# One 64x64 tiling for every product of an attention loop, and PSUM as two rings of two banks

### What does this kernel compute?

```python
x = layernorm(swapaxes(groupnorm(x), -2, -3), ln_g, ln_b)      # 96 x 64 tokens x 64 channels
gate = sigmoid((x @ wg + bg).reshape(*shp, 8, 32))
q = (x @ wq).reshape(*shp, 8, 32) / sqrt(32)
k, v = (x @ wk), (x @ wv)                                      # reshaped alike
aff = einsum('brshc,brthc->brhst', q, k) + 1e9 * (mask - 1)
out = einsum('brhst,brthc->brshc', softmax(aff), v) * gate
return x_in + swapaxes(out.reshape(*shp, 256) @ wo + bo, -2, -3)
```

### What was edited?

Every product of the loop uses a 64x64 tile of the array. z and gate become fp32 products (no hi and lo parts), the transposes become fp32 products with the unit matrix, the output product is split over its rows into two banks, which DVE sums for two tiles at a time into SBUF and POOL adds to x. PSUM is two rings of two banks each, used in turn by the projections and by the turned scores, one pair for scores, and one pair for mix, back and out. The order within a slot and the slots of the fills change, and so do a few steps before the loop.

```diff
-SLOT_USES = [[[("v0", 0), ("v1", 0)], [], [("gate0", 0)]], [[], [("gate1", 0)], [("split", 1)]],
-             [[], [], [("z0", 1), ("z1", 1)]], [[], [("z2", 1), ("z3", 1)], []]]
...
-        wz = sb("wz", [P, 2, H * C], F32R)
+        wz = sb("wz", [P, H * C])
...
+        ring0, ring1, scores, work = ps("ring0", 2), ps("ring1", 2), ps("scores", 2), ps("work", 2)
+        RING = [ring0, ring1]
+        MIX, BACK = work[:, :, 0:HP * VW], work[:, :, HP * VW:HP * VW + P]
+        OUT = work[:, :, HP * VW + P:HP * VW + 2 * P]
...
+        FILLS = {"x": 0, "z0": 3, "z2": 5, "v": 7, "gate": 10}
+        def fills_of(k, last):
+            ahead = [] if last and k >= TPI - TPG else [[("x", 1)], [("z0", 1)], [("z2", 1)], [("v", 1)]][k % TPG]
+            return [(u, k // TPG + more) for u, more in ahead + ([("gate", 0)] if k % TPG == 0 else [])]
+        def turn_item(k):
+            return 9 * (k // TPG + 1) + 2 + 2 * (k % TPG)
...
 ACT, empty(u, it, n)
-                    nc.scalar.activation(xsplit[:], src[:], ACT.Copy).then_inc(hi_ready, 1)
-                    for r in range(2):
-                        rows = slice(r * C, r * C + LAST)
-                        if r == 1:
-                            act.wait_ge(split_ready, g + 1)
-                        copied = nc.scalar.activation(xt[rows, b, :], src[rows, :], ACT.Copy)
+                if u == "x":
+                    nc.scalar.activation(xz[:, b, :].rearrange("p (r c) -> p r c", r=2), src[:, :, 0:2 * P], ACT.Copy)
+                    nc.scalar.activation(xt[:, b, :].rearrange("p (r c) -> p r c", r=2), src[:, :, 2 * P:4 * P],
+                                         ACT.Copy).then_inc(done, 5 if at_start else 1)
+                elif u[0] == "z":
+                    for row in range(2):
+                        copied = nc.scalar.activation(z_sb[:, b, int(u[1]) + row, :], src[:, row, :], ACT.Copy)
...
 DVE, one slot: max(k), [sum for the mean at i=1, for the variance at i=2], shifts(k), then
+                    reciprocal(k-2), which waits for att_turned of tile k-3
+                    gated(k-3), then att(k-2)             (before: reciprocal, att, gated)
+                    for kn in tiles_of(k, LAG_OUT, first, last):
+                        if kn % 2 == 0:
+                            continue
...
+                            nc.vector.reduce_sum(out_sum[:, (kn // TPG) % 2, t:t + 2, :].rearrange("p t c -> p (t c)"),
+                                                 OUT.rearrange("p n c -> p c n"), axis=AXIS.X).then_inc(out_summed, 1)
-                nc.vector.tensor_tensor(y, OUT[:, 0:TPG * C], y, op=ALU.add).then_inc(y_ready, 1)
 POOL
+                nc.gpsimd.tensor_tensor(tiles, tiles, out_sum[:, b, :, :], op=ALU.add).then_inc(y_ready, 1)
...
 PE, fill: x, and z and gate by product()
-                    for t in range(TPG):
-                        done = nc.tensor.transpose(dst[:, t * P:t * P + P],
-                                                   xn_twice[:, t, :, :].rearrange("p n c -> p (n c)"), ident[:])
-                    for part in range(2):
-                        done = nc.tensor.matmul(dst[:], wz[:, part, hp * P:hp * P + P], xsplit[:],
-                                                start=(part == 0), stop=(part == 1))
+                    for kind in range(2):
+                        for t in range(TPG):
+                            for row in range(2):
+                                rows = slice(row * S, row * S + S)
+                                c = kind * 2 * P + t * S
+                                for col in range(2):
+                                    copied = nc.tensor.matmul(into[col * C:col * C + C, row, c:c + S],
+                                                                 xw[rows, t, kind:kind + C], ident[rows, rows],
+                                                              start=True, stop=True)
+            def product(u, it, n, weights, into):
+                pe.nop(nofuse=True)
+                for row in range(2):
+                    rows = slice(row * C, row * C + C)
+                    for col in range(2):
+                        done = nc.tensor.matmul(into[col * C:col * C + C, row, :], weights(rows, row, col),
+                                                xz[rows, n % 2, :], start=True, stop=True)
...
 PE, one slot: scores(k), out(k-4), mix(k-2), back(k-3), turn(k-1), fills   (before: out after mix)
+                    for kn in tiles_of(k, LAG_OUT, first, last):
...
+                        for h2 in range(2):
+                            for part in range(2):
+                                rows = slice(part * S, part * S + S)
+                                for r in range(2):
+                                    done = nc.tensor.matmul(OUT[r * S:r * S + S, part, t * C:t * C + C],
+                                                            gated[rows, kn % 2, r, h2, :],
+                                                            wo_sb[rows, h2, :], start=(h2 == 0), stop=(h2 == 1))
...
-                            done = nc.tensor.transpose(BACK[:, h2 * P:h2 * P + P], att[:, kn % 2, h2, :], ident[:])
+                            for r in range(2):
+                                rows = slice(r * S, r * S + S)
+                                for col in range(2):
+                                    done = nc.tensor.matmul(BACK[col * C:col * C + C, r, h2 * S:h2 * S + S],
+                                                               att[rows, kn % 2, h2, col * C:col * C + C], ident[rows, rows],
+                                                            start=True, stop=True)
...
-                        for hp in range(HP):
-                            done = nc.tensor.transpose(TURN[:, hp * P:hp * P + P],
-                                                       shifts[:, kn % 2, hp, :, :].rearrange("p r t -> p (r t)"), ident[:])
+                        pe.wait_ge(emptied[place(item)], through(it, item) - 1)
+                        for q in range(HP):
+                            for r in range(2):
+                                rows = slice(r * S, r * S + S)
+                                for h2 in range(2):
+                                    done = nc.tensor.matmul(RING[place(item)][h2 * S:h2 * S + S, r, q * S:q * S + S],
+                                                               shifts[rows, kn % 2, h2, q, :], ident[rows, rows],
+                                                            start=True, stop=True)
```

More of the change, by code:

```diff
@@ L123, in msa_column_attention @@
         v_sb = sb("v_sb", [P, GPI, 2, TPG, HP, VW])
-        gate = sb("gate", [P, GPI, 2, TOK])
+        gate = sb("gate", [P, GPI, 2 * TPG, 2, S])
         row_max = sb("row_max", [P, 2, H])
-        shifts = sb("shifts", [P, 2, HP, 2, S])
-        probsT = sb("probsT", [P, 2, HP, P])
+        shifts = sb("shifts", [P, 2, 2, HP, S])
+        probsT = sb("probsT", [P, 2, 2, HP, S])
         recip = sb("recip", [P, 2, 2, HP])
         att = sb("att", [P, 2, 2, P])
-        gated = sb("gated", [P, 2, 2, P])
+        gated = sb("gated", [P, 2, 2, 2, S])
+        out_sum = sb("out_sum", [P, 2, TPG, C])
         def ps(name, banks):
             return ctx.enter_context(nc.psum_tensor(name, [P, banks, 512], F32))
[L136 to L140, removed]
+        ring0, ring1, scores, work = ps("ring0", 2), ps("ring1", 2), ps("scores", 2), ps("work", 2)
+        bank = [t[:, n, :] for t in (ring0, ring1, scores, work) for n in range(2)]
+        RING = [ring0, ring1]
+        MIX, BACK = work[:, :, 0:HP * VW], work[:, :, HP * VW:HP * VW + P]
+        OUT = work[:, :, HP * VW + P:HP * VW + 2 * P]
         x_here = [sem(f"x_here{c}") for c in range(len(LOADS))]
@@ L183, in tiles_of, with place, through, fill_item @@
             return [k - lag] if k - lag < TPI else []
[L185 to L203, removed]
+        PRODUCT_BANKS = [bank[n] for n in (3, 4, 5, 6)]
+        FILLS = {"x": 0, "z0": 3, "z2": 5, "v": 7, "gate": 10}
+        def fills_of(k, last):
+            ahead = [] if last and k >= TPI - TPG else [[("x", 1)], [("z0", 1)], [("z2", 1)], [("v", 1)]][k % TPG]
+            return [(u, k // TPG + more) for u, more in ahead + ([("gate", 0)] if k % TPG == 0 else [])]
+        def place(item):
+            return item % 2
+        def through(it, item):
+            skipped = 1 if isinstance(it, int) and it == ITERS - 1 and item > 18 and item % 2 == 0 else 0
+            return 9 * it + item // 2 + 1 - skipped
+        def fill_item(u, n):
+            return 9 * n + FILLS[u]
+        def turn_item(k):
+            return 9 * (k // TPG + 1) + 2 + 2 * (k % TPG)
         def by_channel(row):
@@ L237, in _, with store @@
                     sp.dma_start(bg_sb[:, h2:h2 + 1], bg.rearrange("(q h a) -> h q a", h=2, a=A)[h2].unsqueeze(2)).then_inc(bg_here, 16)
-            def iteration(it, first, last):
[L240 to L248, removed]
+            def store(g, parts=1):
+                for part in range(parts):
```

(191 more changed lines are left out.)

268 lines of the change are left out of this document (106 added, 162 removed).

### What did one profiled run look like?

How to read it: one execution, slowest core, us unless ns; L and a number is a source line. 1 busy time by engine, 2 the same in 40 slices (tenths; PEclk the granted TensorE clock), 3 DMA queues, 4 the chain that set the end, 5 groups by cost and what they waited for, 6 DMA issues and landing times.

```text
span 201.3 us, 8199 instructions
## 1 busy us (share of the span) xinstructions
PE 183.0 (91%) x3277; PEld 135.1 (67%) x3278; DVE 146.5 (73%) x353; ACT 100.8 (50%) x188; POOL 69.5 (35%) x106
## 2 busy tenths in 40 slices
PE   7779868999999899998999998999989999999872
PEld 2556446687777777676877777776868778776651
DVE  3467567779779779597697797696896987776841
ACT  0212346648366565556474574655574655745210
POOL 8412366712804614425228037145253250000000
PEclk9995799999999999999999999999999999999995
DMA  5910000000100100100100001001001000010011
GB/s 142 237 10 3 2 0 3 0 3 3 30 2 3 29 5 0 26 0 0 26 0 16 14 0 26 0 0 26 0 0 26 0 11 18 0 29 3 3 26 26
DMA packets 3777, 3.78 MB, mean 19 GB/s; under 512 B 1440, under 2 KB 3232, under 8 KB 3760
## 3 DMA queue, kind: packets, MB, share of 16 engines
q1 hardware_dynamic: 3088, 2.69, 5.8%
q10 hardware_dynamic: 640, 0.81, 1.7%
q0 software_dynamic: 32, 0.03, 0.1%
HBM read 1.96 MB, written 1.57 MB: 18 GB/s over the span
## 4 chain that ended last, share of the span: by engine, by line
PE 79%; ACT 7%; issue 5%; DVE 4%; POOL 3%; ACTq 0%; POOLq 0%; DVEq 0%
PE scores L712 14%; PE mix L731 12%; PE back_and_out L748 9%; PE proj L669 9%; PE back_and_out L758 9%; PE turned_scores L770 8%; PE proj L689 6%; PE proj L681 5%; ACT z_sb L368 5%; PE proj L660 3%; DVE gn_stats L417 2%; POOL group_avg L270 2%; PE mix L589 1%; ACT probsT L392 1%; PE scores L638 1%
## 5 line engine op out<-in xcount | busy, mean ns | idle before, releaser
L471 DVE TENSOR_REDUCE row_max<-scores 128x8 f32<-128x512 f32 x48 | 33.2, 692 | 28.8 <-PE scores L712 28.8
L731 PEld LDWEIGHTS mix<-v_sb,probsT 64*64 64x64 f32 x1536 | 29.8, 134 | 12.1 <-issue 9.3
L712 PE MATMUL scores<-z_sb,xt 64*64 64x256 f32 x384 | 31.8, 401 | 6.0 <-ACT z_sb L368 5.1
L478 DVE TENSOR_TENSOR shifts<-scores,row_max 128x512 f32<-128x512 f32 x48 | 33.2, 692 | 2.0
L731 PE MATMUL mix<-v_sb,probsT 64*64 64x33 f32 x1536 | 31.0, 219 | 2.1 <-ACT probsT L392 2.1
L392 ACT ACTIVATE probsT<-turned_scores 128x512 f32<-128x512 f32 x48 | 28.6, 597 | 7.9 <-PE turned_scores L770 6.9
L368 ACT ACTIVATE z_sb<-proj 128x512 f32<-128x512 f32 x45 | 24.4, 596 | 16.0 <-PE proj L669 16.0
L669 PE MATMUL proj<-xsplit,wz 128*128 128x512 f32 x90 | 28.3, 429 | 1.2 <-DVE xsplit L454 1.2
L770 PE MATMUL turned_scores<-ident,shifts 128*128 128x128 f32 x192 | 28.8, 273 | 0.0
L770 PEld LDWEIGHTS turned_scores<-ident,shifts 128*128 128x128 f32 x192 | 23.1, 140 | 3.1
L378 ACT ACTIVATE gate<-proj,half_bg 128x512 f32<-128x512 f32 x24 | 16.5, 686 | 17.4 <-PE proj L689 17.4
(11 more groups left out here) (119 smaller groups left out, 228.1 us busy)
## 6 DMA issues: line engine op xcount, KB each, us to landing
out_y<-x_sb SPq DMA_DIRECT2D x24, 64.0 KB, 2.0
x_sb<-in_x ACTq DMA_DIRECT2D x2, 256.0 KB, 4.6
x_sb<-in_x SPq DMA_DIRECT2D x2, 256.0 KB, 5.7
x_sb<-in_x SPq DMA_DIRECT2D x2, 128.0 KB, 6.4
x_sb<-in_x ACTq DMA_DIRECT2D x2, 128.0 KB, 6.7
wqk_in<-in_L_conv_wq SPq DMA_DIRECT2D x1, 64.0 KB, 6.7
wqk_in<-in_L_conv_wk SPq DMA_DIRECT2D x1, 64.0 KB, 6.8
w_in<-in_L_conv_wv SPq DMA_DIRECT2D x1, 64.0 KB, 6.5
```

Of the source, the lines that this page charges most:

```text
L471: nc.vector.reduce_max(row_max[:, k % 2, :].rearrange("p (h q) -> p h q", h=2), by_head, axis=AXIS.X).then_inc(max_ready, 1)
L478: nc.vector.tensor_tensor(shifts[:, k % 2, :, :, :].rearrange("p q h t -> p h q t"), by_head, row_max[:, k % 2, :].rearrange("p (h q) -> p ...
L712: done = nc.tensor.matmul(scores[r * S:r * S + S, h2, 0:HP * S].rearrange("p (q t) -> p q t", q=HP), xt[rows, b, c:c + S], z_sb[rows, b, : ...
L731: done = nc.tensor.matmul(mix[r * S:r * S + S, h2, q * VW:q * VW + VW], probsT[rows, kn % 2, q, r * S:r * S + S], v_sb[rows, b, r, t, q, : ...
```

### How fast was the old version?

| | before |
|---|---|
| time, median of 3 (lowest to highest) | 203.68 us (203.4 to 205.27) |
| profiled execution: time, span | 203.26 us, 201.3 us |
| mean granted TensorE clock | 0.971 |
| PE busy | 183.0 us (91%), 3277 instructions |
| PEld (weight loads) busy | 135.1 us (67%), 3278 |
| DVE busy | 146.5 us (73%), 353 |
| ACT busy | 100.8 us (50%), 188 |
| POOL busy | 69.5 us (35%), 106 |
| chain that ended last | PE 79%, ACT 7%, issue 5%, DVE 4%, POOL 3% |

### What was expected?

PE was taken to bound the loop, DVE next. Savings of 10 to 17 us over twelve groups, less a third to a half for DVE, left 9 us, plus nearly 1 in the prologue: 194 us, range 184 to 205.

### What happened to the run time?

The edit cost 27.7% of the run time.

| | before | after |
|---|---|---|
| time, median (lowest to highest) | 203.54 us (202.41 to 205.27), 4 runs | 260.25 us (258.98 to 260.81), 4 runs |
| ratio, 95% interval | | 1.277 (1.266 to 1.287) |
| profiled span | 201.3 us | 257.2 us |
| mean granted TensorE clock | 0.971 | 0.923 |
| PE matmul instructions, idle ended by "issue" in the chain | 3277, 5% | 6545, 21% |

The change costs 56.7 us. The page of the kernel after: busy time by engine, granted clock in 40 slices, the DMA queue that brings instructions, the chain that ended last, and the groups with the longest idle time ahead of them.

What follows compares the result with a forecast made beforehand.

Steps and rivals of the forecast that it cites:

- A product of 64 columns costs 0.028 us: PE's small products, priced by the v rate of 0.056 us per 128 columns, four 64x64 tiles running side by side.
- The prediction's own savings: PE's time per tile on output product, both turns and scores: 0.2 to 0.35 us saved a tile.
- The earlier filling of z removes the wait of scores for ACT: z filled a slot earlier removes most of the scores' 4.3 us wait for ACT, about 0.45 us a group.
- DVE gets no real relief: DVE in the loop trades the split and one addition for two reductions of OUT, staying at 94.7 of 120 us.
- takes back a third to a half: PE waiting for DVE, with one scores buffer, in slots with statistics or a reduction, loses this share of the gain.
- 9 us over twelve groups: Loop saving left from 10 to 17 us after the deduction for PE waiting for DVE.
- The way to the other side: Small products bound by issue, turns waiting for ACT in PE's slots: 0.25 us more a slot, 212 us; slower 0.19.
- net 0.8 to 1.4 us a group: PE's loop: tile savings, dearer x turn (+0.46) and shorter ACT wait (about 0.45) netted per group of four tiles.

### Why was the prediction wrong?

The main cause of the 56.7 us: the change doubles PE's instructions, and PE then waits for them to be fetched. The body of PE's hardware loop grew from 1121 to 2223 instructions, and the queue that brings instructions moved 59 packets instead of 13. The wait takes two forms, both shown by runs.

- **The jumps back, 22 us.** A body of 2223 instructions is fetched anew when PE's loop jumps back. PE waits about 4.0 us, runs half of a tile's scores and waits 1.7 to 2.4 us more, and the granted clock is 0.50 for 6.8 us, and the second wait falls into these. With PE's loop written out, and nothing else changed, the kernel took 238.05 us instead of 260.25. The kernel before, given a PE body of 2242 instructions with the same work, went from 203.2 to 210.3 us with its one jump.
- **The pages, the other 35 us.** Outside the jumps PE waited up to 2.3 us at nearly every 256th instruction (256 instructions are called a page of instructions): where PE waits, such pages come about 3.9 us apart on average, and 256 of these instructions often take PE less than that. With PE's loop written out, PE was busy 183.0 us, as in the kernel before, and waited 37 us for nothing that the profile shows, against 0.3 us before. From there, taking 1536 instructions away with all columns kept gave 22.4 us; taking columns away, 22.1 us of PE's busy time, with all instructions kept gave 5.4 us. With PE's loop written out and the scores turned by four 128x128 transposes a tile instead of sixteen small products, 2490 instructions fewer in all, the kernel took 207.2 us.

Point by point:

- *A product of 64 columns costs 0.028 us, so out and the turn of att fall to 0.22 to 0.28 us, the turn of the scores and x come to 0.45 and 0.90, scores to 0.45.* Right for a product between two gaps. With the scores' turn put back to 128x128 transposes, one pass of PE's loop, two groups of four tiles, ran without fetching anything. It showed 0.43 (scores), 0.23 (out) and 0.26 (att turned back), and z and gate took 0.86 to 1.03 a pair of banks. The chain of the changed kernel has about 0.46 for the scores' turn and 0.99 for x. The missing 0.15 us of the scores before goes with the change of tile shape: in the kernel with the scores' turn put back, that turn, the only 128x128 product left in its loop, took 0.59 us instead of 0.44, and the scores 0.43 instead of 0.59. The prediction's own savings add up to 0.18 to 0.30 us a tile without the scores and to 0.32 to 0.44 with them; its sum used 0.2 to 0.35.
- *The earlier filling of z removes the wait of scores for ACT.* Right: it was 5.1 us in all before, and among the waits of PE after the change there is none for z from ACT.
- *DVE gets no real relief and, above 85% of the shorter loop, takes back a third to a half.* Wrong: DVE's busy time fell from 146.5 to 132.1 us. In the changed kernel DVE waits 88 us for the scores, and in the pass without fetches it was busy 9.7 of the 13.2 us of a group (74%) while PE never waited. A group took 13.2 us there against 14.0 before, near the 13.2 that 9 us over twelve groups would need. That is a coincidence: this kernel still had the dearer 128x128 turn, about 0.6 us a group as an estimate from four times 0.15, and no wait for DVE. The full 64x64 tiling was never seen without its waits for instructions.
- *The way to the other side: small products are bound by issue, and each turn waits for ACT to empty its ring; at 0.25 us more a slot the time is 212 us.* The side was right, the mechanism and the size not. From the first to the last maximum of DVE a slot took 4.52 us against 3.41 before, 1.1 more. Issue itself was fast: 64 instructions of mix took 0.44 us. And of the 15.9 us that PE stood idle ahead of the scores' turn, 15.8 was no wait for ACT or any other engine.
- **The step that failed** is the sum itself: it had the products' durations alone, "net 0.8 to 1.4 us a group" in favour of the change, and no term for bringing PE its instructions. That missing term measured 22 us at the jumps back and 35 us at the pages. The rows had what was needed to ask for it. An fp32 product is two loads and two matmuls, and a 128x128 transpose one of each, so the turn of a tile goes from 8 to 64 instructions, out from 16 to 32, the turn of att from 4 to 32, x from 8 to 128 a group. The profile before had the instruction queue at 13 packets, with next to no fetch in most of the loop: a state that a longer body could lose.

### What carries over to other kernels?

Count the instructions of each engine's loop body before and after a change that splits products, beside the durations: an fp32 product counts four on PE, and one 128x128 transpose of two instructions may become sixteen. In a trace, idle time that ends with "issue" in the middle of equal instructions, at a fixed spacing of instructions, and a growing count of packets on the instruction queue mean that the engine waits for its program; then fewer and wider instructions help, and less work in each does not. A long loop body may be better written out, as here (238 against 260 us), since the jump back is then no longer paid. It does not remove the waits at the pages.

### What did the runs show of the hardware?

- When PE was waiting for its pages, it ran on about 3.9 us after it had run on before, on average, and 3.4 to 4.8 us singly. The parts are about 1.4 us from the first instruction of a page to the start of the next transfer, 1.1 us of transfer, and 1.4 us until PE ran on. At 6.4 us of work in a page nothing of it was seen. The Trainium skill, "Advanced Engine Details and Errata", section "ISA Cache", gives 256 instructions a line, which the spacing of the gaps bears out, and 128 KB for TensorE; at 16.4 KB a packet that is, as an estimate, eight lines. It also says "Only 2 cache lines!"; here a loop body of 1121 instructions, more than four lines, was kept from pass to pass, and the measurement decides.
- A body of 1121 PE instructions was kept from pass to pass and one of 2223 or 2242 was not. One of 1776, begun at a page, was kept at one jump back of three. What decides that stays open; it was not tried further.
- At each jump back of the changed kernel, PE stood idle for 4.0 us, began the scores, and the granted clock fell from 1.00 to 0.50 for 6.8 us; a second idle of 1.7 to 2.4 us fell into these. The gaps of up to 1.5 us at the pages left it at 1.00 (150 to 171 us). Of the longer gaps at pages, one of 1.9 us in the changed kernel and one of 1.9 us with PE's loop written out were followed by 3.4 us at 0.50; two others of 1.9 and 2.3 us in the latter were not.
